# One expert number per step, gathered rows read from PSUM, a reordered front and eight dummy products

**Profiler page.** One profiled execution on the slowest core, in us unless ns is written; L12 is line 12 of the kernel. 1 busy time (PEld: TensorE's weight loads), 2 busy tenths in 40 slices (PEclk: granted clock), 3 DMA queues, 4 the chain that ended last, 5 costly groups with the idle time before them and its releaser, 6 DMA issues.

```text
span 371.9 us, 6346 instructions
## 1 busy us (share of the span) xinstructions
PE 301.0 (81%) x1953; PEld 250.2 (67%) x1953; DVE 248.7 (67%) x656; ACT 204.2 (55%) x435; POOL 156.0 (42%) x120
## 2 busy tenths in 40 slices
PE   0879999898968999898989993099899989999600
PEld 0368665455448898796768883088888989989500
DVE  2288678889375476724998999276767667676415
ACT  1476777697375345236557674146656656656400
POOL 7600014145300152000157888506667767667720
PEclk9989989999999999999999999569999999999955
DMA  5398997001289100400125376216768777787497
GB/s 152 95 345 273 323 327 243 2 0 49 65 248 392 40 3 0 86 0 2 28 78 163 139 224 248 84 59 120 125 121 127 129 128 121 132 131 123 58 227 258
DMA packets 47131, 50.83 MB, mean 137 GB/s; under 512 B 5036, under 2 KB 45420, under 8 KB 47100
## 3 DMA queue, kind: packets, MB, share of 16 engines
q1 hardware_dynamic: 38540, 39.42, 34.0%
q0 software_dynamic: 8560, 11.02, 18.1%
HBM read 28.02 MB, written 22.40 MB: 136 GB/s over the span
## 4 chain that ended last, share of the span: by engine, by line
PE 45%; DMA 13%; DVE 12%; issue 11%; POOL 11%; ACT 6%; POOLq 0%; SPq 0%; DVEq 0%; ACTq 0%
PE bank L1301 35%; POOL slots_d L568 9%; DMA sum_d<-y,dest 5%; DMA slot_rows<-slots_d 3%; PE bank L1595 2%; DMA sums_in<-sum_d 2%; DVE g_sb L1057 2%; PE bank L1619 1%; POOL wgath L510 1%; PE bank L1404 1%; ACT exd L662 1%; PE bank L1629 1%; PE bank L1630 1%; DVE kx L964 1%; PE bank L1620 1%
## 5 line engine op out<-in xcount | busy, mean ns | idle before, releaser
L578 POOL DMA_INDIRECT sum_d<-y,dest x47 | 73.0, 1554 | 44.3 <-ACT y L848 22.9
L568 POOL DMA_INDIRECT slots_d<-rows,slot x32 | 40.0, 1250 | 12.8 <-issue 9.4
L1301 PE MATMUL bank<-e_gu_h,e_in_h 128*128 x94 | 35.1, 374 | 0.4 <-DVE e_in_l L1218 0.4
L1595 PE MATMUL bank<-consts,slot_rows 128*128 128x128 f32 x94 | 19.3, 287 | 17.3 <-DMA slot_rows<-slots_d 17.3
L519 POOL TENSOR_TENSOR ex<-ex,rtotal 128x512 f32<-128x512 f32 x8 | 8.4, 1049 | 57.4 <-DVE rtotal L985 57.4
L1301 PE MATMUL bank<-e_gu_l,e_in_h 128*128 x94 | 31.0, 330 | 0.0
L1301 PE MATMUL bank<-e_gu_h,e_in_l 128*128 x94 | 31.0, 330 | 0.0
L840 ACT ACTIVATE sil<-bank 128x176 f32<-128x176 f32 x47 | 14.9, 317 | 26.6 <-PE bank L1301 26.6
L848 ACT ACTIVATE y<-bank,wd 128x256 f32<-128x256 f32 x47 | 22.3, 475 | 9.7 <-PE bank L1630 9.7
L1218 DVE TENSOR_TENSOR e_in_l<-bank,e_in_h 128x256 fp32r<-128x256 f32 x47 | 19.6, 417 | 9.1 <-ACT e_in_h L836 8.9
L1595 PEld LDWEIGHTS bank<-consts,slot_rows 128*128 128x128 f32 x94 | 11.8, 146 | 19.0 <-DMA slot_rows<-slots_d 18.7
(11 more groups left out here) (273 smaller groups left out, 1039.2 us busy)
## 6 DMA issues: line engine op xcount, KB each, us to landing
slot_rows<-slots_d SPq DMA_DIRECT2D x47, 144.0 KB, 2.5
slots_d<-fill SPq DMA_DIRECT2D x5, 1152.0 KB, 12.5
e_gu<-in_e_gu SPq DMA_DIRECT2D x8, 704.0 KB, 10.2
sum_d<-fill SPq DMA_DIRECT2D x3, 1152.0 KB, 12.9
dnA<-in_e_dn SPq DMA_DIRECT2D x2, 1024.0 KB, 7.7
sums_in<-sum_d SPq DMA_DIRECT2D x2, 1024.0 KB, 7.4
sgu<-in_s_gu SPq DMA_DIRECT2D x10, 128.0 KB, 2.3
res<-in_x SPq DMA_DIRECT2D x2, 512.0 KB, 4.5
```

The lines of the kernel that those rows point to most:

```text
L568: pool.indirect_dma_start(slots_d, bass.IndirectOffsetOnAxis(slot[:, i * TOPK + k:i * TOPK + k + 1], 0), rows[:, i, :], None, bounds_check ...
L578: pool.indirect_dma_start(sum_d[s % SUMS], bass.IndirectOffsetOnAxis(dest[:, s % RING:s % RING + 1], 0), y[:, s % RING, :], None, bounds_c ...
L1301: ins = MM(out, a_, b_, start=start and j == 0, stop=stop and j == len(parts) - 1, **kw)
L1595: ins = TR(bank[2 + s % 2][:, P * k:P * k + P], slot_rows[:, s % RING, P * k:P * k + P], I)
```

**Starting point.**

| what | before |
|---|---|
| time, median of 3 runs | 376.13 us (376.0 to 379.05) |
| profiled execution, its own time | 373.75 us |
| its span in the profile | 371.9 us |
| TensorE busy | 301.0 us (81%) |
| VectorE busy | 248.7 us (67%) |
| ScalarE busy | 204.2 us (55%) |
| GpSimd busy | 156.0 us (42%) |
| granted TensorE clock, 20 to 25 us / 25 to 30 us / 30 to 40 us | 0.82 / 0.84 / 1.00 |
| granted TensorE clock, 245 to 260 us / 260 to 350 us | 0.88 / 1.00 |

**Computes.**

```python
hidden = einsum('bct,bcd->bdt', x128, w[conditions])      # gathered 32x32 matrices; 1024 rows of 256
h1 = rmsnorm(hidden, ln1_w); q, k, v = h1 @ Wq.T, h1 @ Wk.T, h1 @ Wv.T
attn = softmax(causal(q @ k.T / 4)) @ v @ Wo.T
mod = 0.1 * tanh(attn @ A);  h = rmsnorm(hidden, ln2_w)
x = x + hidden + (silu(h @ W_in.T + mod * (h @ A) @ B) * (h @ W_up.T)) @ W_down.T
h = x @ W.T + adapter(x)                                   # per batch element
comb = top-4 of softmax(h @ router_w.T), renormalized      # 16 experts of width 176
x = x + sum_e comb[:, e] * (silu(h @ g_e) * (h @ u_e)) @ d_e + sigmoid(h @ sg) * shared(h)
```

**Modification.** Four edits:

- The expert loop loads three numbers before it starts and then one number in each step, in place of six and then four at every fourth step.
- The gathered products (`hid`) stay in PSUM, in banks 0 to 3 for the first four tiles and in banks 6 and 7 for the last four. Squares, normalization and the residual add read them there; the copy to `hn` is gone, and the residual add of all tiles at once is now eight adds of one tile each, at several places.
- TensorE multiplies tiles 0 to 4, then transposes half zero, and then multiplies tiles 5 to 7; VectorE normalizes half zero before it spreads tiles 5 to 7. The Q/K/V weights are loaded after the second gather, not the fourth.
- Eight products of 512 columns whose result nobody reads stand on TensorE before the first K product.

```diff
+WARM = 8
+        def hid_of(i):
+            if i < 4:
+                return bank[(2, 3, 0, 1)[i]][:, 0:D]
+            return bank[6 + (i - 4) // 2][:, D * (i % 2):D * (i % 2) + D]
...
-            sp.wait_ge(gathered[TILES // 2 - 1], 16)
+            sp.wait_ge(gathered[1], 16)
...
-            def keep_hid(h):
-                for g in range(2 * h, 2 * h + 2):
-                    act_e.wait_ge(hid_ready, 2 * g + 2)
-                    A(hn[:, 2 * g:2 * g + 2].rearrange("p t d -> p (t d)"), bank[g][:, :], ACT.Copy).then_inc(hid_kept, 1)
             def square_hid(h):
                 for i in range(4 * h, 4 * h + 4):
-                    act_e.wait_ge(hid_kept, i // 2 + 1)
-                    A(hnorm[:, i], hn[:, i], ACT.Square, accum_out=ssq[:, i:i + 1]).then_inc(ssq_ready, 1)
+                    act_e.wait_ge(hid_ready, i + 1 if h == 0 else i // 2 * 2 + 2)
+                    A(hnorm[:, i], hid_of(i), ACT.Square, accum_out=ssq[:, i:i + 1]).then_inc(ssq_ready, 1)
...
+            def add_hid(i):
+                dve.wait_ge(ssq_ready, i + 1 if i < 4 else i // 2 * 2 + 2)
+                V.tensor_tensor(res[:, i], hid_of(i), res[:, i], ALU.add).then_inc(res_added, 1)
-            for i in range(6):
+            for i in range(5):
                 on_batches(i)
+                if i >= 2:
+                    add_hid(i - 2)
...
             mean_square(0)
-            on_batches(6)
-            on_batches(7)
             normalize(0)
+            for i in range(5, TILES):
+                on_batches(i)
+            add_hid(3)
             dve.wait_ge(ld_norm, 16)
             qkv_low(0)
             qkv_low(1)
             low_hT(0)
             mean_square(1)
             normalize(1)
+            for i in range(4, TILES):
+                add_hid(i)
...
-            V.tensor_tensor(res[:], hn[:], res[:], ALU.add)
...
-            for i in range(TILES):
+            def gathered_hid(i):
                 pe.wait_ge(wbd_ready, i + 1)
                 pe.wait_ge(ld_x[i // 4], 16)
-                MM(bank[i // 2][:, D * (i % 2):D * (i % 2) + D], wbd[:, i].rearrange("p b d -> p (b d)"), res[:, i],
+                MM(hid_of(i), wbd[:, i].rearrange("p b d -> p (b d)"), res[:, i],
                    start=True, stop=True).then_inc(hid_ready, 1)
+            for i in range(5):
+                gathered_hid(i)
...
             turn_hid(0)
+            for i in range(5, TILES):
+                gathered_hid(i)
+            pe.wait_ge(bf_ready, 2)
+            pe.wait_ge(res_added, 4)
+            for i in range(WARM):
+                MM(bank[0][:, :], ident_b[:], spread(causal_b[:], 1, HEADS), start=True, stop=True)
             pe.wait_ge(wqkv_lo, 2)
             pe.wait_ge(hT_hi, 2)
             pe.wait_ge(hT_lo, 2)
             qk(0, 1)
+            pe.wait_ge(res_added, TILES)
             turn_hid(1)
...
-            experts = list(experts_of(0, PIPE0 + RING))
+            experts = list(experts_of(0, 3))
...
-                if s % RING == PIPE0 + 1 and s + RING - 1 < SLOT_TILES:
-                    experts.extend(experts_of(s + RING - 1, min(RING, SLOT_TILES - s - RING + 1)))
+                if s + 3 < SLOT_TILES:
+                    experts.extend(experts_of(s + 3, 1))
```

More of the change, by code:

```diff
@@ L177, in program @@
         kx = sb("kx", [P, 2, KC, 8, 8, SEQ])
-        hn = sb("hn", [P, TILES, D], at=h_at["kx"][0])
         zone_b = top[0]
@@ L310, in program @@
             sem, ("l1_hi", "l1_lo", "egu_hi", "egu_lo", "sgu_hi", "sgu_lo_dve", "sdn_hi", "sdn_lo_dve", "sh_lo_pool"))
-        hid_kept, hnT_ready, hT_hi, hT_lo = map(sem, ("hid_kept", "hnT_ready", "hT_hi", "hT_lo"))
+        res_added, hnT_ready, hT_hi, hT_lo = map(sem, ("res_added", "hnT_ready", "hT_hi", "hT_lo"))
         k_mm, q_mm, v_mm, k_kept, q_kept, v_kept = map(sem, ("k_mm", "q_mm", "v_mm", "k_kept", "q_kept", "v_kept"))
@@ L616, in qkv_high @@
                 A(wqkv_h[:, :, k], wqkv[:, :, k], ACT.Copy, scale=norm_w[:, 0, k:k + 1]).then_inc(wqkv_hi, 1)
-            keep_hid(0)
             square_hid(0)
@@ L622, in _ @@
             qkv_high(1)
-            keep_hid(1)
             keep_hT(0)
@@ L923, in normalize @@
                 for i in range(4 * h, 4 * h + 4):
-                    V.tensor_scalar(hnorm[:, i], hn[:, i], rstd[:, i:i + 1], None, ALU.mult).then_inc(hn_ready, 1)
+                    V.tensor_scalar(hnorm[:, i], hid_of(i), rstd[:, i:i + 1], None, ALU.mult).then_inc(hn_ready, 1)
             def low_hT(h):
```

**After the run.** Faster: a run takes 1.1% less time than it did.

The changed kernel takes 372.85 us (median of four, 372.58 to 373.48), beside 377.2 us of the kernel before on the same chip: 0.9888 of it, 95% interval 0.9852 to 0.9923. That is 4.2 us less (0.0112 x 377.2).

A forecast was written before the change was run, and what follows sets the result against it. The prediction took TensorE as the limit in the slot loop, with the front also on the chain that sets the end; 5.5 + 1 + 1.5 = 8 us, 376.1 to 368.1 us, range 363.5 to 373.5.

The forecast's parts named there:

- the two places: The loop over 47 slot tiles and the front, both said to lie on the chain that sets the end.
- 5.5 us for the reads: Slot loop: ten reads of four cost 6 to 9 us; single reads hide this, and 5.5 us was kept.
- 1 + 1.5 us for the front: Before and in the Q/K products: 1 us from reordered work and dropped copies, 1.5 us from dummy products.
- Reads are hidden: Slot loop: one number per step should be read while queued products run, so its cost does not show.
- The feared case: Slot loop: unhidden latency per read, 44 reads at 0.6 us, about 20 us more, near 394 us; slower by over 1%: 0.06.
- Waits for rows would take part of it back: Slot loop: each load waits for a scatter, so faster TensorE waits more for rows; 5.5 us kept of 6 to 9.
- Half zero ahead and weights behind the last gather: Front, before the first Q/K product at 22.73: with copies gone and only weights' low parts behind the gather, 1 us less.
- The clock of the K products: Front: first twelve products at 0.38 us each; dummies in idle time before may return up to 1.8 us, 1.5 kept.
- The residual adds, given no term: Front: the residual add partly leaves VectorE's path, counted as no further gain.

**Why the prediction was right in direction and wrong in size.**

The kernel was forecast at 8 us less and is 4.2 us less. The direction and the two places were right, and the time fell inside the range (363.5 to 373.5 us), near its upper end. What failed is the sizing of both terms: 5.5 us for the reads, where 3.0 to 3.3 were measured, and 1 + 1.5 us for the front, where about 1.2 was.

**The main cause.** Reading one expert number per step, rather than four at every fourth step, is most of the gain. Put alone into the kernel before, it gives 0.9914 of the time (0.9872 to 0.9957), 3.3 us. Taken out of the changed kernel it costs 3 us (0.9969 against 0.9888). The rest, 0.3% or about 1.2 us, is the front. The front's interval just includes nothing (0.9931 to 1.0007 with reads of four). The parts add up, 3.3 + 1.2 = 4.5 beside 4.2 measured, though each is known only to 1.5 us or so.

**Reads are hidden: right.** Before, ten gaps ahead of `turn_act`, 4.5 us in all, had nothing to wait for. With single reads the trace has none. The feared case, a latency per read that cannot be hidden, with 394 us, didn't come.

**Waits for rows would take part of it back: right, but mis-sized.** From a cost of 6 to 9 us for ten reads of four I kept 5.5; 3 came. The price was taken from one step, whose gap of 0.64 us is the longest of the ten; all ten sum to 4.5 us. And the loads of a tile's rows wait until the scatter-add of eight tiles back has landed: in the chain, 3.73 us for the scatter, 0.4 for VectorE, 3.36 for the load. In the changed kernel TensorE waited 5.9 us for rows in eight places, where the kernel before had 1.5 us in four. The test is a kernel in which the tiles that carry weight and destination have eight places instead of four: these waits fell to 3.1 us, VectorE's own wait for scatters (17.4 us) vanished, the loop went from 103.5 to 98.1 us and the kernel to 367.8 us, 0.9741 of the kernel before. With eight places the reads of four cost 1.45%, 5.5 us by the ratios (4.3 by the medians). So my 5.5 is near the worth of the reads where this wait is loosened, at its upper end; in the kernel as it is, I allowed too little for it.

**Half zero ahead and weights behind the last gather would save 1 us before K: wrong.** K started at 22.80 us instead of 22.73. Normalizing straight from PSUM takes 1.66 us for four tiles where the copy in SBUF took 1.14, and VectorE was at it until 18.39 us, where the kernel before spread its last gather at 17.92. Then came three spreads, a residual add (0.34), the low parts of the weights (1.85) and those of the transposed rows (1.20), to 22.38 us, only 0.2 us before the 22.59 of the kernel before; the dummies held TensorE to 22.80, and without them K started at 22.47. The Trainium skill, "VectorE: DVE Perf Modes", section "Why PSUM operands drop a tier", says that an fp32 operand in PSUM leaves VectorE at its single rate. The traces agree on the direction: 0.415 us against 0.285 us a tile.

**The clock of the K products: right size, wrong cause, partly lost.** They took 4.58 us before, with a granted clock of 0.64 between 22.5 and 25 us and 0.60 between 25 and 27, and 0.23 us each after, at 1.00. I had put that down to the dummies. But in the trace without dummies the products also run at 0.23 us each, and the transposes of half one start at 26.05 us instead of 26.03. (The time, 0.9875 instead of 0.9888, agrees, within an interval of 0.8% to either side.) In the old order dummies do work: the twelve take 2.89 us, beside 5.46 in the same kernel without dummies. The Trainium skill, "TensorE: Matmul & The Clock Gate", Part 1, says that the clock follows how busy the array has been recently; the order's effect fits that.

**The residual adds, given no term: wrong.** The products of tiles 4 to 7 now lie in banks 6 and 7, which the transposes of half one overwrite. So these transposes wait for four residual adds on VectorE, until 25.98 us; TensorE is idle 0.56 us before them. Of the 2.5 us forecast for the front, 1.1 us arrives in the traces: the transposes start at 26.03 instead of 27.14, the loop at 241.1 instead of 242.0.

**What to carry to other kernels.**

Spread register reads over the steps of a loop, where products in flight hide each of them; a burst of four showed up as a gap of up to 0.64 us. Before counting on that time, follow the ring of buffers that feeds the loop: here the tiny destination and weight tiles, not the large ones, tied each load to a scatter still under way, and doubling their places took off another 5 us, where the whole change took 4.2 (with reads of four, it took off 3). If operands move to PSUM, price the slower reads and ask which later write waits for the last of them; and before adding dummy products, see whether the real work can stand in the gap.

**What had not been expected of the hardware.**

- One profiled execution can mislead by as much as the effect. The loop of 47 tiles took 102.9, 103.5, 106.4, 102.2, 100.5 and 108.1 us in six traces with four places for the destinations (the last in an execution of 377.88 us of a kernel whose others took 370.54 to 374.8), and the time of the kernel before ranged from 373.75 to 381.73 us, while the changed kernel stayed within 0.9 us in its four runs. Why it varies was not tested.
- The granted clock in the records does not always follow the products. In the run with single reads alone the twelve K products followed each other at 0.43 us, as most of them did in the kernel before (0.23 at the upper level), and yet the record says 1.00 between 22.5 and 30 us:

```profile
26.90 0.63 PE L1301 MATMUL bank<-hT_l,wqkv_h 128*128 128x512 f32 x1
27.33 0.63 PE L1301 MATMUL bank<-hT_h,wqkv_l 128*128 128x512 f32 x1
27.75 0.63 PE L1301 MATMUL bank<-hT_h,wqkv_h 128*128 128x512 f32 x1
```

```profile
22.50:25.00 2.50, 1.22 (x3) 1.06 (x4) 1.45 (x4) 2.26 (x11) 0.00 (x0) 1.00 1.09 372
25.00:27.00 2.00, 2.00 (x6) 1.52 (x6) 1.96 (x6) 1.90 (x2) 0.00 (x0) 1.00 1.03 389
```

  The first fence is the timeline of TensorE (start, duration). The second is the table by stretches of the same run: its length, busy time of TensorE, weight load, VectorE, ScalarE and GpSimd with the number of instructions, granted clock, DMA share and GB/s. The distance between starts is the surer sign.
- The clock was already low before the dummy products of the old order began, and rose while they ran. The eight transposes before them took 1.71 us, where eight take 0.87 us later in the same chain. The first dummies followed each other at 0.42 us and the last at about 0.2, and the K products behind them at 0.23. The record says 1.00 here too.
